# A ConvNeXt block and a windowed graph convolution: the third stage written out unit by unit instead of a loop of fourteen units

## The diff under test

On ScalarE, VectorE and TensorE the three parts of the third stage (written out, hardware loop, written out) become one Python loop over all 196 units, so that every unit is written out with constants. The flags (`ahead1`, `pre`, `post`, `early` and the others) are computed from n and come out as before for each unit. The slots themselves, SyncE and GpSimd are not touched, and neither is the second stage.

```diff
--- before.py
+++ after.py
@@ -472,14 +472,9 @@
             square_xa(0, 0)
             act_slot(-2, -1, 12, unit=False, ahead1=False, pre=False)
             act_slot(-1, -1, 13, unit=False, pre=False)
-            for n in range(2 * WX):
-                act_slot(n, n // WX, n)
-            with act.Fori(1, NI // 2 - 1) as j:
-                for r in range(2 * WX):
-                    act_slot(2 * WX * j + r, 2 * j + r // WX, r)
-            for r in range(2 * WX):
-                n = NU - 2 * WX + r
-                act_slot(n, NI - 2 + r // WX, r, ahead1=n + 1 < NU, ahead2=n + 2 < NU, pre=r < WX, early=False)
+            for n in range(NU):
+                i = n // WX
+                act_slot(n, i, n % (2 * WX), ahead1=n + 1 < NU, ahead2=n + 2 < NU, pre=i + 1 < NI, early=i + 2 < NI)
 
 
 
@@ -751,14 +746,10 @@
             dve_slot(-1, -1, -1, 13, unit=False, before=False, pre=False, post=False)
             for b in range(2):
                 dve.wait_ge(x1_out[b], 16 * G * (NI // 2))
-            for n in range(2 * WX):
-                dve_slot(n, n // WX, 0, n, before=n > 0, post=n >= WX)
-            with dve.Fori(1, NI // 2 - 1) as j:
-                for r in range(2 * WX):
-                    dve_slot(2 * WX * j + r, 2 * j + r // WX, j, r)
-            for r in range(2 * WX):
-                n = NU - 2 * WX + r
-                dve_slot(n, NI - 2 + r // WX, NI // 2 - 1, r, ahead1=n + 1 < NU, ahead2=n + 2 < NU, pre=r < WX)
+            for n in range(NU):
+                i = n // WX
+                dve_slot(n, i, i // 2, n % (2 * WX), before=n > 0, ahead1=n + 1 < NU, ahead2=n + 2 < NU, pre=i + 1 < NI,
+                         post=i > 0)
             for level in range(3):
                 fold(NU - 1, 1, 1, level)
             best(NU - 1, 1, NI - 1, 1, WX - 1, 1)
@@ -1041,15 +1032,10 @@
             pe_slot(-2, -1, -1, 12, unit=False, ahead1=False, pre=False, post=False)
             pe_slot(-1, -1, -1, 13, unit=False, pre=False, post=False)
             pe.wait_ge(s["xb_done"], 2)
-            for r in range(2 * WX):
-                pe_slot(r, r // WX, 0, r, post=r >= WX)
-            with pe.Fori(1, NI // 2 - 1) as j:
-                for r in range(2 * WX):
-                    pe_slot(2 * WX * j + r, 2 * j + r // WX, j, r)
-            for r in range(2 * WX):
-                n = NU - 2 * WX + r
-                pe_slot(n, NI - 2 + r // WX, NI // 2 - 1, r, ahead1=n + 1 < NU, ahead2=n + 2 < NU, ahead3=n + 3 < NU,
-                        pre=r < WX, early=False)
+            for n in range(NU):
+                i = n // WX
+                pe_slot(n, i, i // 2, n % (2 * WX), ahead1=n + 1 < NU, ahead2=n + 2 < NU, ahead3=n + 3 < NU,
+                        pre=i + 1 < NI, post=i > 0, early=i + 2 < NI)
             for gp in range(2):
                 fc2(NI - 1, 1, gp, at=7 - gp)
```

## The program it belongs to

```python
# block 1
h = depthwise_conv7x7(x) + conv_b
h = layernorm over channels (h) * ln_g + ln_b
h = gelu(h @ w1 + b1) @ w2 + b2              # 24 -> 96 -> 24
x1 = h * layer_scale + x
# block 2
y = (x1 @ fc1_w.T + fc1_b) * fc1_s + fc1_t
for each 8 x 8 window of y (64 nodes of 24 channels):
    dist = pairwise distances of the normalised nodes
    idx = the 9 nearest of each node         # itself among them
    feat = [x_i, x_j - x_i] for the 9 neighbours
    h = gelu((feat @ ew.T + eb) * es + et)   # 48 -> 48
    h = max over the 9 neighbours
out = (h @ fc2_w.T + fc2_b) * fc2_s + fc2_t + x1
```

## Baseline

| | |
|---|---|
| time, median of 3 runs | 1928.23 us (1925.34 to 1932.23) |
| the profiled execution's own time | 1938.88 us |
| its span, first to last instruction | 1937.1 us |
| granted TensorE clock over the span | 0.927 of full speed |
| busy: PE, DVE, ACT, POOL | 87%, 70%, 56%, 17% |

### Its profile

One profiled execution on the slowest core, in us unless ns is written; L12 is line 12 of the kernel. 1 busy time (PEld: TensorE's weight loads), 2 busy tenths in 40 slices (PEclk: granted clock), 3 DMA queues, 4 the chain that ended last, 5 costly groups with the idle time before them and its releaser, 6 DMA issues.

```text
span 1937.1 us, 53480 instructions
## 1 busy us (share of the span) xinstructions
PE 1693.2 (87%) x17450; PEld 860.9 (44%) x17450; DVE 1354.7 (70%) x6005; ACT 1083.5 (56%) x2434; POOL 319.9 (17%) x97
## 2 busy tenths in 40 slices
PE   7999999998888888888988888888888888988886
PEld 3444444333444444444444444444444444444443
DVE  3221244333688878787878888887868787878886
ACT  0100476665566656565656666665656565656664
POOL 2000466664011111110001111111111110101110
PEclk9999699998799989899999999998989899999997
DMA  8774244444000000000000000000000000000000
GB/s 142 150 147 96 57 105 112 111 111 109 8 24 23 24 24 23 19 24 9 22 23 23 24 23 24 23 23 24 24 24 23 18 15 18 22 24 23 16 16 16
DMA packets 146108, 85.69 MB, mean 44 GB/s; under 512 B 116160, under 2 KB 143040, under 8 KB 145856
## 3 DMA queue, kind: packets, MB, share of 16 engines
q1 hardware_dynamic: 145856, 82.38, 18.7%
HBM read 53.43 MB, written 28.90 MB: 43 GB/s over the span
## 4 chain that ended last, share of the span: by engine, by line
PE 40%; DVE 25%; issue 12%; ACT 12%; SPq 8%; ACTq 1%; DMA 0%; POOL 0%; DVEq 0%; POOLq 0%
PE bank L782 8%; DVE mx L682 7%; PE bank L981 7%; DVE onehot L666 6%; DVE marked L658 5%; PE bank L971 5%; ACT gz L416 5%; SPq L222 4%; DVE t L653 4%; PE bank L947 3%; ACT pb L408 3%; PE bank L880 2%; ACT slot L433 2%; SPq L231 2%; PE bank L929 2%
## 5 line engine op out<-in xcount | busy, mean ns | idle before, releaser
L416 ACT ACTIVATE gz<-bank,gb 112x512 f32<-112x512 f32 x784 | 500.4, 696 | 347.2 <-PE bank L981 346.2
L666 DVE TENSOR_SCALAR onehot<-slot 128x256 bf16<-128x256 bf16 x1568 | 296.4, 221 | 144.3 <-PE bank L929 53.9
L336 POOL TENSOR_TENSOR rn<-nv,mhalf 128x28 f32<-128x28 f32 x28 | 145.7, 5204 | 1240.1 <-DVE onehot L666 1235.3
L981 PE MATMUL bank<-onehot,pb 64*48 64x512 bf16 x4704 | 315.6, 404 | 0.0
L682 DVE TENSOR_TENSOR mx<-gz 112x512 f32<-112x512 f32 x392 | 267.1, 682 | 41.9 <-ACT gz L416 41.6
L971 PE MATMUL bank<-yb,wd 24*64 24x512 f32 x3136 | 247.9, 682 | 50.3 <-issue 39.4
L682 DVE TENSOR_TENSOR mx<-mx 112x256 f32<-112x256 f32 (+1 forms) x784 | 277.6, 354 | 13.7
L981 PEld LDWEIGHTS bank<-onehot,pb 64*48 64x48 bf16 x4704 | 117.5, 105 | 278.9 <-issue 205.3
L325 POOL TENSOR_TENSOR rs<-ve,mhalf 112x16 f32<-112x16 f32 x56 | 162.4, 2899 | 287.5 <-DVE ve L562 287.5
L423 ACT ACTIVATE gz<-bank,gb 112x256 f32<-112x256 f32 x196 | 92.8, 473 | 196.2 <-DVE og L690 108.5
L408 ACT CAST pb<-bank 128x192 bf16<-128x192 f32 x588 | 198.9, 338 | 3.6 <-PE bank L962 3.5
(11 more groups left out here) (86 smaller groups left out, 2181.9 us busy)
## 6 DMA issues: line engine op xcount, KB each, us to landing
xrow<-in_x SPq DMA_DIRECT2D x24, 392.0 KB
ht<-conv_d SPq DMA_DIRECT2D x112, 84.0 KB
xt<-in_x SPq DMA_DIRECT2D x112, 84.0 KB
x_d<-x1o SPq DMA_DIRECT2D x112, 84.0 KB
ht<-x_d SPq DMA_DIRECT2D x112, 84.0 KB
xt<-x_d SPq DMA_DIRECT2D x56, 168.0 KB, 3.0
out<-x1o SPq DMA_DIRECT2D x224, 42.0 KB
conv_d<-x1o SPq DMA_DIRECT2D x24, 196.0 KB
```

The lines of the kernel that those rows point to most:

```text
L336: nc.gpsimd.tensor_tensor(rn[:, :], nv[:, :], mhalf[:, :], ALU.pow).then_inc(s["rn_done"], 1)
L416: nc.scalar.activation(gz[:, k, t, 0:NB, :].rearrange("p k i -> p (k i)"), bank[0:OP, t, :], ACT.Gelu, bias=gb[0:OP, 0:1], scale=1.0).then ...
L666: last = nc.vector.tensor_scalar(onehot[:, k, :, t, :], slot[:, k, :, :], float(t + 1 - 99), None, ALU.is_equal)
L981: last = mm(bank[64 * c:64 * c + O, 2 * gp + u, :], pb[64 * u:64 * u + 64, k, part, 2 * gp + h, :], onehot[64 * u:64 * u + 64, k, 2 * gp + ...
```

## Forecast, written ahead of the run

TensorE (PE) bounds the kernel, its eleven third-stage branches back lying on the chain. Saving 77.3 us gives 1938.9 - 77.3 = 1861.6 us profiled; scaled, 1928.2 - 76.9 = 1851.3 us median, other terms at nothing; range 1835 to 1884.

## Timing with the edit

The edit saved 4.2% of the run time.

The changed kernel takes 1850.5 us (median of 4 runs, 1840.2 to 1857.3) against 1930.2 us of the kernel before (4 runs): a ratio of 0.958, 95% interval 0.954 to 0.963. The forecast was 1851 us. The profiled execution took 1843.7 us, its span is 1841.9, and the mean granted clock 0.970 (0.927 before).

The account below looks back on a forecast made before the run.

Parts of the forecast that it names:

- The term of the branches: Third stage, units 14 to 181: removing eleven branches back saves 77.3 us profiled, 76.9 scaled to the median.
- the first pass: Third-stage loop, 593.40 to 690.11 us, no branch before it: 96.71 us, taken as the price of each of twelve passes.
- the upper bound from the straight-line half, 88: Half pass just before the third-stage loop, 47.9 us: twelve passes at that pace take 1149.6 us, 88 saved.
- The split: Each third-stage branch costs 7.03 us: 3.58 of wait, 3.45 by difference of low-clock work and disturbed phase.
- The two branches run beside each other.: Third-stage branches of PE (TensorE) and DVE (VectorE) overlap; PE's ends last, so PE's time is the price.
- Register arithmetic at nothing: Third-stage loops: register arithmetic and separate waits cost nothing; 0.3 to 0.6 us a half pass lies within the bound of 88.
- Fetching at nothing: Third stage written out: instruction fetching costs 0, as each pass is fetched already; some 11 packets fewer than 152 on q8.
- The clock of 0.96 or more over all passes: Sign expected in the changed trace: granted clock of 0.96 or more over all former third-stage passes.
- Only the wait goes: First rival: at third-stage branches the slow spells stay, 39.4 us saved, about 1889 us median; 9%.
- Exposed fetches: Second rival: straight-line code stalls PE on instruction blocks; one in three stalling gives 1980 us median; 4%.
- A wait that comes round with the units: Third rival: the branch is cheap, the wait recurs every fourteenth unit from another cause and stays; no change; 3%.

Follow-up runs that it names:

- half the branches: Kernel before, its three third-stage loops kept with bodies of twenty-eight units, five branches back instead of eleven: median 1878.4 us, ratio 0.970.
- the long idle: Kernel after, with TensorE waiting at the eleven former branch places for a GpSimd memset of 3700 columns: median 1952.0 us, ratio 1.010.
- The short-bodied loop: Second stage's loops, twelve passes of four steps; written out too on top of the kernel after: median 1851.1 us, ratio 0.960.

## Review

### Why the prediction was right

*The term of the branches.* Forecast 77.3 us, measured 85.0 in the same stretch; between the medians forecast 76.9 and measured 79.7. The price per pass was taken from the first pass, 96.71 us; the passes now average 1152.8 / 12 = 96.1, and a half pass at full clock takes 47.8 (95.6 a pass). The first pass was too dear by the two slow spells it held (0.96 in both halves of the earlier trace rows), which I had read and not taken out. For the stretch the upper bound from the straight-line half, 88, was nearer; for the medians the forecast was. That the median fell within 1 us of the 1851 forecast is partly luck: the kernel before ran 2 us above the 1928.2 that the forecast started from, and the saving was 3 us above the forecast one.

*The split.* The waits were 3.58 us a branch, as read. The other part was forecast by difference at 3.45 us a branch; net it is (85.0 - 39.4) / 11 = 4.1. Its mechanism is now shown: an idle of 3.3 us without a branch brings slow spells too. Gross, TensorE's busy time fell by 6.5 us a branch, but 2.0 of it came back as waits for ScalarE's copies, a term that the prediction didn't have.

*"The two branches run beside each other."* Right as far as it went: with TensorE's loop kept, removing the others gives nothing. But VectorE's is not free once TensorE's is gone (24.9 us in the stretch), so that the whole change was needed on these two engines.

*Register arithmetic at nothing.* Right as far as it was tried: ScalarE's loop, with its register arithmetic, can stay at no cost. With half the branches all three engines keep theirs, and what is left, 33.5 us, is no more than five of eleven branches (5 x 7.7 = 38.5).

*Fetching at nothing.* Right in time. In packets I was wrong: 24 fewer on q8 (128 against 152), where I had said 11. Half the branches leave 137, so a branch costs about two packets, not one. They are TensorE's: with its loop alone kept q8 moves 152, with its loop alone written out 128. The window of a pass in the earlier trace rows began behind the branch's wait and left out a packet that moved in it; from 690.1 to 793.2 us there are 11. "What the loop executes is fetched again on every pass already", from 62 bytes per instruction over the whole program, holds for TensorE's third stage but not everywhere: the second stage's loops move no packet from 250 to 448 us, and ScalarE's loop in the third stage moves fewer than its straight-line code does.

*The clock of 0.96 or more over all passes:* 0.99 over the stretch.

*The rivals.* "Only the wait goes" (1889 us) falls with the result and with the long idle; what speaks for it is true, slow spells come without branches too (0.97 in the window from 872.1 us), but over units 14 to 181 the clock is 0.99. "Exposed fetches" falls: no wait by "issue" of TensorE's matmuls is left in the stretch. "A wait that comes round with the units" falls with half the branches, where it comes five times. The Trainium skill gives 108 ns for a compare-and-branch in "Advanced Engine Details and Errata", section "Control Flow Timing", and by that, as an estimate, eleven branches would be worth 1.2 us. The short-bodied loop, where removal changes nothing that can be measured, doesn't contradict it, and the long-bodied one, with 3.3 to 3.9 us a branch, does by a factor of thirty.

*Open:* where between eight and twenty-four steps of text a body stops being kept, what besides length decides it, and why waits of 0.88 to 1.25 us brought the slow spell at some places and not at others, while one of 0.78 us never did, were not tried further.

### What to carry to other kernels

Before unrolling a loop, look at the wait on the bounding engine at each branch and at whether instruction packets move while it runs: here a loop whose text is kept had nothing to give, and one whose text is fetched again on each pass gave the wait and the slow matmuls behind it. Price an idle of some 3 us on TensorE at more than its length: here 39.4 us of waits were worth 80 to 85. After removing the longest of several waits that lie beside each other, look at the second one, as it becomes visible only then.

### What the runs showed of the hardware

A branch back of TensorE with a long body waited 3.0 to 4.5 us (3.3 to 3.9 in the kernel before) and fetched about two 16 KB packets more than straight-line code; with a short body it waited for nothing and no packet moved. An idle of TensorE of 3.3 to 4.5 us in the third stage, at a branch or at a semaphore, was followed each time by matmuls at the lower clock (2.29 to 2.76 us for 24 gathers against 1.48). Eleven idles of 3.3 us behind a semaphore cost 95.9 us, 2.6 times their length, with VectorE held up by GpSimd's memset meanwhile (3.35 us for two one-hots against 0.36); eleven idles of 0.78 us cost 12.8 us. Straight-line code of the 168 units ran off 106 packets on q8 from unit 14 to 181, without one wait of TensorE's matmuls that is put down to "issue".
